# Decoder layer on eight cores: projections without padding, masked copies, a new order of work and loads on two queues

## The diff under test

The query and key weights are no longer padded: their 256 columns are put in an order in which each tile of 32 rows holds two heads, one of the first unit and one of the second. One product of 128 rows thus serves a group of either unit. ScalarE copies it out once for each unit, with a per-partition scale of ones and zeros that keeps the 16 rows of that unit's head, and a bias that is zero in the other rows, or one in the keys' row that meets the maximum. The maximum of the first sublayer's second unit goes to row 0 of a tile.

The loads are shared by the queues of SyncE and ScalarE. The index projection and scores stand ahead of the other projections in TensorE's list. GpSimd writes the ones and the pads that VectorE wrote, and makes the four bf16 copies of the second layer's keys that ScalarE made. The rest of each list, and the use of the PSUM banks, is ordered anew; the steps are the same.

```diff
-        ("load_x", 0, 0), ("load_x", 0, 1), ("load_idx",), ("load_biases",), ("load_x", 1, 0), ("load_x", 1, 1),
-        ("load_w", "k"), ("load_w", "q"), ("load_ctx",), ("load_pads",), ("load_v",), ("load_tri",), ("load_late",),
...
+        ("load_x", 0, 0), ("load_idx",), ("load_x", 1, 0), ("load_w", "q"), ("load_w", "k"), ("load_ctx",),
+        ("load_pads",), ("load_tri",), ("load_wo",), ("m_load", 1, 0, 0, 0), ("m_load", 1, 0, 0, 1),
...
+        ("setup",), ("tables",), ("fill_ones",), ("root", 1, 0, 0), ("root", 1, 0, 1), ("root", 1, 1, 0),
+        ("root", 1, 1, 1), ("rotate_cos", 0), ("rotate_sin", "k", 1, 0), ("rotate_sin", "k", 0, 0),
+        ("rotate_sum", "k", 0, 0), ("rotate_sin", "k", 0, 1), ("rotate_cos", 1), ("fill", "k", 1), ("fill", "k", 0),
+        ("rotate_sin", "k", 1, 1), ("rotate_sum", "k", 0, 1), ("fill", "q", 1), ("cast", "k2", 0, 0),
+        ("rotate_sum", "k", 1, 0), ("fill", "q", 0), ("x_bias", 1), ("rotate_sum", "k", 1, 1), ("cast", "k2", 1, 0),
+        ("cast", "k2", 0, 1), ("cast", "k2", 1, 1), ("x_bias", 0), ("root", 2, 0, 0), ("rotate_sin", "q", 0, 0),
...
-        ("xn_out", 0, 0), ("xn_out", 0, 1), ("idx_out", 0, 0), ("idx_relu", 0, 0), ("xn_out", 1, 0),
-        ("ctx_values", 1), ("idx_out", 0, 1), ("ctx_values", 0), ("project_out", "k", 0, 0), ("idx_relu", 0, 1),
-        ("cast", "k1", 0, 0), ("idx_out", 1, 0), ("project_out", "q", 0, 0), ("cast", "q1", 0, 0),
-        ("project_out", "q", 0, 1), ("cast", "q1", 0, 1), ("turn_out", "k", 1, 0), ("cast", "k2", 1, 0),
-        ("turn_out", "k", 0, 0), ("cast", "k2", 0, 0), ("project_out", "k", 0, 1), ("cast", "k1", 0, 1), ("v_out", 0),
...
+        ("load_x", 0, 1), ("load_biases",), ("load_x", 1, 1), ("load_v",), ("load_rope",), ("load_bo",), ("load_wb",),
+        ("xn_out", 0, 0), ("idx_out", 0, 0), ("xn_out", 0, 1), ("xn_out", 1, 0), ("idx_relu", 0, 0),
+        ("idx_out", 0, 1), ("project_out", "k", 0, 0), ("idx_relu", 0, 1), ("ctx_values", 0),
+        ("project_out", "k", 0, 1), ("v_out", 0), ("cast", "k1", 0, 0), ("xn_out", 1, 1), ("ctx_values", 1),
...
-        ("topk_max", 0, 0, 0), ("fill", "k", 0), ("topk_replace", 0, 0, 0), ("topk_max", 0, 0, 1),
-        ("topk_replace", 0, 0, 1), ("fill", "k", 1), ("fill", "q", 0), ("topk_max", 0, 0, 2),
-        ("topk_replace", 0, 0, 2), ("fill", "q", 1), ("topk_max", 0, 0, 3), ("topk_replace", 0, 0, 3),
...
+        ("topk_max", 0, 0, 0), ("topk_replace", 0, 0, 0), ("topk_max", 0, 0, 1), ("topk_replace", 0, 0, 1),
+        ("topk_max", 0, 0, 2), ("topk_replace", 0, 0, 2), ("topk_max", 0, 0, 3), ("topk_replace", 0, 0, 3),
+        ("topk_max", 0, 1, 0), ("topk_max", 0, 0, 4), ("topk_replace", 0, 1, 0), ("topk_replace", 0, 0, 4),
+        ("topk_max", 0, 1, 1), ("topk_max", 0, 0, 5), ("topk_replace", 0, 0, 5), ("topk_replace", 0, 1, 1),
+        ("topk_max", 0, 0, 6), ("topk_max", 0, 1, 2), ("topk_replace", 0, 1, 2), ("topk_replace", 0, 0, 6),
+        ("topk_max", 0, 1, 3), ("topk_max", 0, 0, 7), ("topk_replace", 0, 0, 7), ("mask", 0, 0),
...
-        ("keep_warm", 9), ("xn_turn", 0, 0), ("xn_turn", 0, 1), ("idx_project", 0, 0), ("project", "k", 0, 0),
-        ("idx_scores", 0, 0), ("xn_turn", 1, 0), ("idx_project", 0, 1), ("project", "q", 0, 0), ("idx_scores", 0, 1),
-        ("idx_project", 1, 0), ("project", "q", 0, 1), ("turn", "k", 1, 0), ("project", "k", 0, 1),
-        ("turn", "k", 0, 0), ("maxima", 1, 0, 0, 0), ("project_v", 0), ("turn", "k", 1, 1), ("xn_turn", 1, 1),
-        ("m_turn", 1, 0, 0, 0), ("maxima", 1, 0, 0, 1), ("mask_turn", 0, 0), ("idx_scores", 1, 0),
-        ("project", "q", 1, 0), ("project", "q", 1, 1), ("scores", 1, 0, 0, 0), ("project", "k", 1, 0),
-        ("project", "k", 1, 1), ("maxima", 1, 1, 0, 0), ("project_v", 1), ("maxima", 1, 1, 0, 1),
...
+        ("keep_warm", 9), ("xn_turn", 0, 0), ("idx_project", 0, 0), ("xn_turn", 0, 1), ("xn_turn", 1, 0),
+        ("idx_scores", 0, 0), ("idx_project", 0, 1), ("project", "k", 0), ("idx_scores", 0, 1), ("xn_turn", 1, 1),
+        ("project_v", 0), ("project", "q", 0), ("idx_project", 1, 0), ("project", "q", 1), ("mask_turn", 0, 0),
+        ("maxima", 1, 0, 0, 0), ("bias_w",), ("idx_scores", 1, 0), ("project", "k", 1), ("turn", "k", 0, 0),
+        ("maxima", 1, 0, 0, 1), ("m_turn", 1, 0, 0, 0), ("project_v", 1), ("turn", "k", 0, 1), ("turn", "k", 1, 0),
+        ("m_turn", 1, 0, 0, 1), ("maxima", 1, 0, 1, 0), ("scores", 1, 0, 0, 0), ("turn", "k", 1, 1), ("center_w",),
...
-        wqk_sb = sb("wqk_sb", [P, HALVES, 2, GROUPS * P])
+        wqk_sb = sb("wqk_sb", [P, HALVES, 2, DIM])
...
-        biases_sb = sb("biases_sb", [P, 2 * GROUPS + HALVES + 1])
+        biases_sb = sb("biases_sb", [P, 2 * GROUPS + HALVES + 1 + PARITIES])
         b_of = {"q": biases_sb[:, 0:GROUPS], "k": biases_sb[:, GROUPS:2 * GROUPS]}
-        bv_sb, bi_sb = biases_sb[:, 2 * GROUPS:2 * GROUPS + HALVES], biases_sb[:, 2 * GROUPS + HALVES:]
+        bv_sb, bi_sb = biases_sb[:, 2 * GROUPS:2 * GROUPS + HALVES], biases_sb[:, 2 * GROUPS + HALVES:2 * GROUPS + HALVES + 1]
+        rows_of = [biases_sb[:, 2 * GROUPS + HALVES + 1 + u:2 * GROUPS + HALVES + 2 + u] for u in range(PARITIES)]
...
+        def loads_of(queue):
...
+            def load_w(t):
+                i = "qk".index(t)
+                queue.dma_start(wqk_sb[:, :, i, :], wqk[:, i, :].rearrange(by_half, p=P)).then_inc(w_loaded[t], 16)
...
                 sp.wait_ge(m_out_done[b], nth_unit(a, t, u))
-                sp.dma_start(feat[f"q{a}"][b][MAX_ROW::TILE, PER_UNIT * u:PER_UNIT * (u + 1), tile_of(t)],
+                at = 0 if a == 1 and u == 1 else MAX_ROW
+                sp.dma_start(feat[f"q{a}"][b][at::TILE, PER_UNIT * u:PER_UNIT * (u + 1), tile_of(t)],
                              m_rows[a][b][:, t, u, :]).then_inc(m_loaded[unit(t, u)][b], 16)
...
+            run("sync", dict(**loads_of(sp), m_load=m_load, store=store))
...
+            def fill_ones():
+                for v in (*vals[1], *vals[2]):
+                    ins = pool.memset(v[:, :, :, DH:], 1.0)
+                ins.then_inc(ones_done, 1)
...
             def project_out(t, b, u):
                 once(bias_loaded, 16)
-                act.wait_ge(raw_ready[t + "1"][b], u + 1)
-                src = bank_of("project", t, b, u)
+                act.wait_ge(raw_ready[t + "1"][b], 1)
+                src = bank_of("project", t, b)
                 for n, g in enumerate(groups_of(u)):
                     ins = act.activation(feat[t + "1"][b][:, g, :], src[:, n * SEQ:(n + 1) * SEQ], ACT.Identity,
-                                         bias=b_of[t][:, g:g + 1])
+                                         bias=b_of[t][:, g:g + 1], scale=rows_of[u])
                 ins.then_inc(feat_done[t + "1"][b], 1)
...
-            def project(t, b, u):
-                dst = take_bank(("project", t, b, u), feat_done[t + "1"][b], u + 1)
+            def project(t, b):
+                dst = take_bank(("project", t, b), feat_done[t + "1"][b], PARITIES)
                 once(w_loaded[t], 16)
                 pe.wait_ge(ft_done[b], nth_norm(1, TT - 1))
-                for n, g in enumerate(groups_of(u)):
+                for n in range(HALVES):
                     for f in range(HALVES):
-                        ins = pe.matmul(dst[:, n * SEQ:(n + 1) * SEQ], wqk_sb[:, f, "qk".index(t), g * P:(g + 1) * P],
+                        ins = pe.matmul(dst[:, n * SEQ:(n + 1) * SEQ], wqk_sb[:, f, "qk".index(t), n * P:(n + 1) * P],
                                         xnT[b][:, f, :], start=(f == 0), stop=(f == 1))
                 ins.then_inc(raw_ready[t + "1"][b], 1)
...
-    def padded(w):
-        apart = np.zeros((*w.shape[:-1], HEADS, TILE), np.float32)
-        apart[..., 0:DH] = w.reshape(*w.shape[:-1], HEADS, DH)
-        return apart
+    def by_tile(w):
+        w = w.reshape(*w.shape[:-1], PARITIES, HALVES, TILES, DH)
+        return np.moveaxis(w, -4, -2).reshape(*w.shape[:-4], DIM)
     bi = np.concatenate([g[a + "wqi_b"], g[a + "wki_b"]])[:, None]
-    bq, bk = padded(g[a + "wq_b"]), padded(g[a + "wk_b"])
-    bk[:, MAX_ROW] = 1.0
-    columns = [v.reshape(-1, P).T for v in (bq, bk, g[a + "wv_b"])]
+    rows = (np.arange(P)[:, None] // DH % PARITIES == np.arange(PARITIES)).astype(np.float32)
+    b_of = {}
+    for t in ("wq_b", "wk_b"):
+        apart = np.zeros((GROUPS, TILES, PARITIES, DH), np.float32)
+        for grp in range(GROUPS):
+            apart[grp, :, grp // PER_UNIT] = g[a + t].reshape(GROUPS, TILES, DH)[grp]
+            if t == "wk_b":
+                apart[grp, :, 1 - grp // PER_UNIT, 0] = 1.0
+        b_of[t] = apart.reshape(GROUPS, P).T
     arrays = dict(
         x=g["x"], ctx=g["ctx_1024"], wi=np.concatenate([g[a + "wqi_w"], g[a + "wki_w"]], axis=1),
-        biases=np.concatenate([*columns, bi], axis=1),
-        wqk=np.stack([padded(g[a + "wq_w"]).reshape(DIM, -1), padded(g[a + "wk_w"]).reshape(DIM, -1)], axis=1),
```

(99 more changed lines are left out.)

147 lines of the change are left out of this document (63 added, 84 removed), and 6 rows, old and new, of the table BANKS_TAKEN.

## The program it belongs to

```python
# x, ctx: (16, 256, 256); 16 heads of 16
# 1: self-attention; keys are 64 chosen of the first 128, and the last 128
q, k, v = heads(xn @ wq + bq), heads(xn @ wk + bk), heads(xn @ wv + bv)
idx = relu((xn @ wqi + bqi) @ (xn[:, :128] @ wki + bki).T)
top_idx = top_k(idx, 64)
scores = concat([q @ k_assoc[top_idx].T, q @ k_work.T]) * scale
x = x + (softmax(scores) @ concat([v_assoc[top_idx], v_work])) @ wo + bo
# 2: dilated causal attention on ctx, q and k rotated (xpos)
q, k, v = xpos(xn), xpos(ctx), ctx
x = x + weighted_sum_of_dilated_softmax(q, k, v)
# 3: top-2 of 8 low-rank experts
w = softmax(top_k(xn @ Wg, 2))
x = x + sum_e w_e * (xn @ A_e) @ B_e
```

## Baseline

| | |
|---|---|
| time, median of 3 runs | 123.65 us (123.36 to 123.81) |
| profiled execution, its own time | 124.14 us |
| span of the profiled core | 122.4 us (all cores 119.8 to 122.4) |
| TensorE busy | 103.4 us (84%) |
| VectorE busy | 86.5 us (71%) |
| ScalarE busy | 69.3 us (57%) |
| GpSimd busy | 44.8 us (37%) |
| mean granted TensorE clock, this core | 0.930 |

### Profiler output for the unedited kernel

One profiled execution on the slowest core, in us unless ns is written; L12 is line 12 of the kernel. 1 busy time (PEld: TensorE's weight loads), 2 busy tenths in 40 slices (PEclk: granted clock), 3 DMA queues, 4 the chain that ended last, 5 costly groups with the idle time before them and its releaser, 6 DMA issues.

```text
span 122.4 us, 3595 instructions; the slowest of 8 cores (119.8 to 122.4 us)
## 1 busy us (share of the span) xinstructions
PE 103.4 (84%) x1393; PEld 73.6 (60%) x1393; DVE 86.5 (71%) x242; ACT 69.3 (57%) x143; POOL 44.8 (37%) x105
## 2 busy tenths in 40 slices
PE   3931999979999999989999999987599969898851
PEld 1321687766887677568665876664464648776620
DVE  6560059899999979898285835589839795738861
ACT  4040069997489451549726836694654676884320
POOL 5460299910000000620035004583944263667350
PEclk9995589999999999999999999999855999999995
DMA  3689930000000000000000000000000000000112
GB/s 89 143 183 375 265 106 0 3 0 5 1 3 0 0 7 3 7 0 5 1 5 4 0 7 0 5 0 6 1 5 3 7 1 7 0 5 0 43 36 92
DMA packets 4111, 4.36 MB, mean 36 GB/s; under 512 B 512, under 2 KB 3456, under 8 KB 4096
## 3 DMA queue, kind: packets, MB, share of 16 engines
q1 hardware_dynamic: 4096, 4.14, 12.2%
HBM read 3.55 MB, written 0.52 MB: 33 GB/s over the span
## 4 chain that ended last, share of the span: by engine, by line
PE 58%; DVE 19%; issue 11%; ACT 4%; DMA 3%; POOL 1%; SPq 1%; DVEq 0%; ACTq 0%
PE pair L809 16%; PE pair L943 10%; PE pair L849 6%; DVE neg_max_b L697 4%; PE pair L918 4%; ACT expo_b L602 4%; PE pair L967 3%; PE pair L888 3%; PE pair L859 3%; DMA x_in_b<-in_x 3%; DVE work_b L684 2%; PE pair L907 2%; PE pair L952 2%; PE pair L868 2%; DVE max_b L680 2%
## 5 line engine op out<-in xcount | busy, mean ns | idle before, releaser
L697 DVE TENSOR_REDUCE neg_max_b<-pair 128x4 f32<-128x1024 f32 (+1 forms) x32 | 33.6, 1082 | 8.0 <-PE pair L809 7.9
L602 ACT ACTIVATE expo_b<-pair 128x1024 f32<-128x1024 f32 (+1 forms) x32 | 27.7, 912 | 14.4 <-PE pair L809 14.4
L849 PE MATMUL pair<-xnT_b,wqk_sb 128*128 128x256 f32 x64 | 16.9, 416 | 3.5 <-DMA wqk_sb<-in_wqk 3.5
L809 PE MATMUL pair<-feat_q_b,feat_k_b 32*128 32x128 f32 x448 | 17.5, 290 | 1.5 <-ACT expo_b L602 0.8
L809 PEld LDWEIGHTS pair<-feat_q_b,feat_k_b 32*128 32x128 f32 x448 | 14.5, 190 | 5.0 <-issue 4.5
L943 PE MATMUL pair<-expo_b,vals_b 128*32 128x128 f32 x448 | 16.2, 286 | 0.9 <-ACT expo_b L602 0.9
L849 PEld LDWEIGHTS pair<-xnT_b,wqk_sb 128*128 128x128 f32 x64 | 12.8, 208 | 5.6 <-issue 3.7
L680 DVE MAX8 max_b<-work_b 128x8 f32<-128x128 f32 x32 | 9.0, 290 | 7.9 <-issue 7.2
L943 PEld LDWEIGHTS pair<-expo_b,vals_b 128*32 128x32 f32 x448 | 11.8, 113 | 3.7 <-ACT expo_b L602 1.4
L514 POOL TENSOR_SCALAR_AFFINE_SELECT expo_b<-expo_b 128x512 f32<-128x512 f32 x16 | 9.9, 638 | 8.8 <-ACT expo_b L602 8.7
L454 POOL TENSOR_TENSOR var_eps_b<-mv_b,eps_t 128x1 f32<-128x1 f32 x12 | 2.5, 205 | 28.7 <-DVE mv_b L662 28.7
(11 more groups left out here) (108 smaller groups left out, 176.5 us busy)
## 6 DMA issues: line engine op xcount, KB each, us to landing
wqk_sb<-in_wqk SPq DMA_DIRECT2D x2, 512.0 KB, 8.5
x_in_b<-in_x SPq DMA_DIRECT2D x4, 128.0 KB, 3.5
ctx_both<-in_ctx SPq DMA_DIRECT2D x1, 512.0 KB, 7.4
out<-x_in_b SPq DMA_DIRECT2D x4, 128.0 KB, 1.7
wo_gh_sb<-in_wo_gh SPq DMA_DIRECT2D x1, 392.0 KB, 6.4
pads_sb<-in_pads SPq DMA_DIRECT2D x1, 256.0 KB, 8.9
wv_sb<-in_wv SPq DMA_DIRECT2D x1, 256.0 KB, 8.6
feat_q_b<-m_rows_b SPq DMA_DIRECT2D x16, 4.0 KB
```

The source lines that it names most:

```text
L602: act.activation(expo[b][:, slot_of(a, t, u), 2 * pr:2 * pr + 2, 0:width], pair_of(("scores", a, b, t, u), pr)[:, :, 0:width], ACT.Exp, sc ...
L697: dve.tensor_reduce(dst, src, AX.X, ALU.max, negate=True).then_inc(mx_done[b], 1)
L809: return pe.matmul(dst, lhsT, rhs, start=start, stop=stop, tile_position=(TILE * i, 0), skip_group_check=True)
L849: ins = pe.matmul(dst[:, n * SEQ:(n + 1) * SEQ], wqk_sb[:, f, "qk".index(t), g * P:(g + 1) * P], xnT[b][:, f, :], start=(f == 0), stop=(f ...
```

## Measured

The kernel now needs 5.1% less time.

The kernel after takes 117.35 us (median of 4 runs, 117.0 in the fastest), against 123.5 us before: a ratio of 0.9493, 95% interval 0.9446 to 0.9540. One of the four, at 123.43 us with one die at a lower clock, is in the median of 117.35 but not in the ratio, and such executions are in no ratio and no median of the experiments. The other three are 117.0, 117.09 and 117.61 us. By the ratio the gain is 0.0507 x 123.5 = 6.3 us. The predicted range, 113.5 to 119.3 us around 116.2, held the time.

A forecast was written before the change was run, and what follows sets the result against it. The prediction took TensorE to bound the kernel: 123.65 us, less 7.3 for halved projections and 1.5 for idle time closed, plus 1.3 for later waits, gives about 116.2 us, range 113.5 to 119.3.

The forecast's parts named there:

- TensorE as the bound, 7.3 us for the matmuls: Query and key projections: TensorE bounds the kernel, so 32 matmuls fewer, at 3.65 us per sixteen, give 7.3 us.
- gave back 1.3 us for later waits on VectorE and ScalarE: Later in the kernel, a faster TensorE runs into waits on VectorE and ScalarE, which costs 1.3 us.
- ScalarE's copies keep their size, with a mask as scale.: ScalarE's copies out of PSUM: the mask as scale leaves their size unchanged; no time was counted for it.
- The earlier start: Kernel start: index scores go ahead of projections, mask ready by about 17 us, TensorE filled to about 22.5, not 25.1.
- GpSimd's copies of the keys: GpSimd takes four fills and four copies in a stretch where it was idle; no time of their own was counted.
- 1.5 us of idle time closed: Kernel start: the earlier start closes 1.5 us of TensorE's idle time beyond the halving.
- The other side: Gaps hold TensorE at 1.2 GHz some 8 us longer, second-layer keys come late from GpSimd: 125 us; slower, chance 0.04.

## Afterwards

### Why the prediction came out right, and where its steps were off

**The main cause.** The gain of 6.3 us comes from the 32 projection matmuls left out, together with lists of all engines in which that shows. With the new lists and each projection product made twice, so that 64 matmuls are back, the kernel took 122.3 us, 0.9881 of the time before; without the second set the ratio is 0.9493. So the halving is worth 0.0388 of 123.5 us, 4.8 us, and all the rest by itself 1.5 us, each to about 1 us by the intervals. The two don't add up in the other direction. The kernel before, with half of each projection's sum left out and so with 32 matmuls in the old lists, gained nothing (ratio 1.0065, 1.0014 to 1.0116).

**TensorE as the bound, 7.3 us for the matmuls.** The prediction took TensorE for the bound in the stretch, priced 32 matmuls at 7.3 us from two groups of sixteen at 3.65 us, and gave back 1.3 us for later waits on VectorE and ScalarE, 6.0 us in all. The direction holds in the new lists: with 64 matmuls the projections are 73% of the chain of waits from 14 to 33 us. But 2.5 us came back and not 1.3, which left 4.8. With 32 matmuls the chain moves to ScalarE, which works without a break behind the first key projection, 9.80 of 10 us from 20 to 30 us.

**"ScalarE's copies keep their size, with a mask as scale."** This step was wrong. The sixteen copies went from 467 ns to 560, 1.5 us in sum, and just where ScalarE had become the chain. With an immediate in place of the mask they take 470 ns and the kernel 115.4 us, a ratio of 0.9353. So the mask costs 1.7 us by the ratios, most of the 2.5 us that came back, if it costs nothing while TensorE is the chain; the kernel with 64 matmuls was not run without it. The Trainium skill, page "ScalarE: Activation LUTs", section "What ACT_TABLE_LOAD costs", states that each [128,1] pointer operand adds about 93 ns to an ACTIVATE; the copies had one such operand before, the bias, and have two after, and the trace agrees with 93 ns.

**The earlier start.** The prediction had the top-k start at once when the index scores go first, a mask at about 17 us, and the first maxima at 22.5 us instead of 25.1. On the profiled core the top-k started at 12.0 us and the mask came at 20.6, as two top-k take turns in VectorE's list and the second one's scores came at 16.7. The first masked products came at 21.8, since the projections end shortly before, so the late mask cost little. The prediction read the start of one core: the wait of 3.5 us for the key weights was 2.7 to 3.7 us on four of the eight cores before and 0 to 1.1 us on the others. Over all eight the first masked products moved by 2.1 us in the median, from 24.0 to 21.9. In the old lists the early scores alone gave 0.4% (ratio 0.9957): VectorE's next step was a fill that waited for the pads until 15.6 us. Beside halved products and early scores, moving the fills away was worth 1 to 2% (ratio 1.0196 to 0.9991, from one and two executions).

**GpSimd's copies of the keys.** The prediction put the four copies on GpSimd in a stretch where it was idle, and gave them no term. Put back on ScalarE they cost 2.3 us (ratio 0.9680, 119.8 us). That this is near their own 2.5 us of work is chance. On all eight cores TensorE waits 1.5 us for a copy of the maxima that stands behind them in ScalarE's list; on two cores its clock then falls, and those two come out of the stretch another 1.3 us later. The time is that of the slowest core.

**The loads.** No term either. With all loads on one queue, in the order of the kernel before, the ratio is 0.9384 against 0.9493, so the new loads cost 1.3 us. The third tile of x was issued earlier on two queues, at 1.72 us against 2.69, and yet it was used later, at 8.04 us against 5.89; VectorE's list holds the first batch's second norm behind it. The Trainium skill, page "DMA: Bandwidth & Descriptors", section "Issuing engines are not separate DMA queues", says that transfers started by different engines end up on the same 16 DMA engines and interleave; the trace agrees, as the tile lands later with the second queue's loads in flight beside it. Which part is the second queue's and which the order's was not separated.

**What was luck.** Three effects that the prediction had at nothing nearly cancel: the mask costs 1.7 us, the loads cost 1.3, and the copies on GpSimd save 2.3. The 1.5 us of idle time closed is also what all but the halving was worth, but that figure holds these three as well. So the total, 117.35 us for 116.2, is closer than its steps were.

**The other side.** The prediction's slow case was that TensorE's clock stays at 1.2 GHz in gaps for longer than before. It did not come true in the kernel after: on all eight cores the records show the full clock from 20 to 80 us, and the spell at half clock between 8 and 20 us, on seven cores before and on five after, is no longer than it was (a mean of 0.72 there at the lowest, in both). But it is what happened, in part of the cores, to every kernel with halved products in the old lists. With halved products alone, TensorE waited 2.6 to 2.8 us for a mask on every core, until 37 to 39.5 us. Five of the eight cores then lost clock and ended at 122.2 to 124.8 us; on one of them eight matmuls took 3.78 us instead of 2.00. The time is that of the slowest core, so 123.6 to 125.7 us came out for the halved products with or without the early scores and the moved fills.

**Why halving alone gives nothing.** The clock is not the reason, as the three cores that kept it ended at 120.1 to 121.0 us, against 119.8 to 122.4 before. Three engines were nearly level there. With half the matmuls left out TensorE waited 4.5 us for masks of VectorE, which was 94% busy from 30 to 40 us. With half the top-k taken out besides, it waited 1.8 us at the same place for ScalarE's copies, which the old list has behind two exps, and the time was 122.8 us, 1.8 us better. One core there kept its clock and ended at 116.9 us, as early as the earliest core of the kernel with halved products, early scores and the fills on GpSimd (117.2). My first two theories, that the halving alone or VectorE's top-k alone decides, both fell. That the three effects (VectorE's order and fills, ScalarE's order, and the clock after a gap) together hide it fits the runs; how they share it was not separated, and no run put only one engine's new list in place.
